# Four more exponential slots, one fc2 weight buffer and new instruction orders in a transformer layer (LayerNorm, causal attention, mixture of experts)

**Profile.** The page is one execution under the profiler, slowest core; times in us unless marked ns, Lnnn a source line. Parts: engine busy times, 40 slices in busy tenths (PEclk is TensorE's granted clock), DMA queues, the critical chain, the costliest instruction groups (busy, mean ns, idle before and its releaser), DMA issues. The chain is left out here.

```text
span 2213.4 us, 44608 instructions
## 1 busy us (share of the span) xinstructions
PE 2055.4 (93%) x17544; PEld 1249.0 (56%) x17544; DVE 1691.3 (76%) x3186; ACT 1541.8 (70%) x3258; POOL 685.0 (31%) x638
## 2 busy tenths in 40 slices
PE   6938999999999999999999999999999999999437
PEld 4524566566656665565556665666566656665125
DVE  5446987878878887888888887888788878776453
ACT  3403778687887788777878777877877887887400
POOL 3066324133303231142304321333032311322762
PEclk9965999999999999999999999999999999999768
DMA  5793210022112221122203111221122111000544
GB/s 190 258 139 32 56 38 18 8 53 46 31 30 41 44 46 30 25 44 36 54 14 57 31 36 30 48 46 31 30 47 43 41 30 33 18 18 12 174 132 138
DMA packets 104240, 123.57 MB, mean 56 GB/s; under 512 B 44818, under 2 KB 80148, under 8 KB 102500
## 3 DMA queue, kind: packets, MB, share of 16 engines
q1 hardware_dynamic: 94948, 101.56, 20.6%
q0 software_dynamic: 9088, 19.22, 3.6%
HBM read 80.30 MB, written 39.92 MB: 54 GB/s over the span
## 5 line engine op out<-in xcount | busy, mean ns | idle before, releaser
L1223 DVE TENSOR_REDUCE part<-bank 128x1 f32<-128x512 f32 (+3 forms) x2304 | 1356.1, 640 | 318.1 <-PE bank L932 228.2
L783 ACT ACTIVATE zone<-bank 128x512 f32<-128x512 f32 (+3 forms) x2304 | 1156.1, 572 | 423.5 <-PE bank L954 252.9
L932 PE MATMUL bank<-k_op,q_op 48*128 48x512 f32 (+3 forms) x2304 | 834.8, 490 | 23.5 <-DMA k_op<-qk_d 16.3
L954 PE MATMUL bank<-q_op,k_op 50*128 50x512 f32 (+3 forms) x2304 | 816.3, 475 | 16.9 <-DMA q_op<-rows 16.9
L984 PE MATMUL bank<-zone,v_op 128*17 128x512 f32 (+3 forms) x4608 | 568.5, 567 | 3.9 <-ACT zone L783 3.4
L954 PEld LDWEIGHTS bank<-q_op,k_op 50*128 50x128 f32 x2304 | 352.1, 187 | 255.5 <-issue 112.8
L686 POOL TENSOR_TENSOR tanh<-tanh,zone 128x512 f32<-128x512 f32 x160 | 205.3, 1283 | 897.1 <-ACT tanh L804 896.8
L932 PEld LDWEIGHTS bank<-k_op,q_op 48*128 48x128 f32 x2304 | 354.1, 189 | 214.6 <-issue 110.5
L1016 PE MATMUL bank<-slab_xt,w_sb 64*128 64x256 f32 x2560 | 399.7, 381 | 0.1
L1030 PE MATMUL bank<-w_sb,zone 64*128 64x256 f32 x2560 | 395.3, 380 | 0.6 <-POOL zone L688 0.6
L1030 PEld LDWEIGHTS bank<-w_sb,zone 64*128 64x128 f32 x2560 | 289.1, 187 | 29.7 <-issue 7.0
(11 more groups left out here) (121 smaller groups left out, 1293.2 us busy)
## 6 DMA issues: line engine op xcount, KB each, us to landing
qk_d<-zone SPq DMA_DIRECT2D x16, 1024.0 KB, 5.4
q_op<-qk_d SPq DMA_DIRECT2D x48, 256.0 KB, 6.2
k_op<-qk_d SPq DMA_DIRECT2D x48, 256.0 KB, 6.1
y_d<-y_sb SPq DMA_DIRECT2D x40, 256.0 KB, 2.0
zone<-in_x SPq DMA_DIRECT2D x16, 512.0 KB, 6.5
w_sb<-in_w SPq DMA_DIRECT2D x32, 256.0 KB, 4.4
w_sb<-in_w SPq DMA_DIRECT2D x8, 1024.0 KB, 5.3
xn_d<-zone SPq DMA_DIRECT2D x8, 512.0 KB, 8.4
```

The lines of the kernel that those rows point to most:

```text
L783: s.activation(prob[:, k % P_SLOTS, off:], bank[plan.bank[x]][:, 0:CH - off], ACT.Exp).then_inc(s_done, 1)
L932: last = t.matmul(o[:, 0:w], q_[own, i * P:(i + 1) * P], km[own, j * CH:j * CH + w], start=True, stop=True)
L954: last = t.matmul(o[:, 0:CH - off], k_[own, b * P:(b + 1) * P], q[own, c * CH + off:(c + 1) * CH], start=True, stop=True)
L1223: v.tensor_reduce(part[:, h, i, j:j + 1], bank[plan.bank[x]][:, 0:w], AX.X, ALU.max).then_inc(m_free, 1)
```

**Old kernel.**

| what | us |
|---|---|
| median of 3 runs | 2214.56 (2213.94 to 2216.12) |
| the profiled execution, its own time | 2215.14 |
| its span | 2213.4 |
| TensorE busy | 2055.4 (93%) |
| VectorE busy | 1691.3 (76%) |
| ScalarE busy | 1541.8 (70%) |
| GpSimd busy | 685.0 (31%) |

**Task.**

```python
x  = query                                   # (1, 4096, 256) fp32
xn = layernorm(x)
# attention: 16 heads of 16, causal over 4096 tokens
q, k, v = split(xn @ in_proj_weight.T);  q = q / sqrt(16)
attn = softmax(q @ k.T + causal_mask) @ v;  attn = attn @ out_proj_weight
# experts: 8 experts, top 2, capacity 1280 slots each
gates, idx = top_k(softmax(xn @ wg), 2)      # slots beyond the capacity are dropped
h = silu(disp @ fc1_w + fc1_b)               # (8, 1280, 1024)
y = h @ fc2_w + fc2_b                        # (8, 1280, 256)
ffn = layernorm(xn + sum(gates * y[pos])) * gamma + beta
out = x + attn + ffn
```

**Change tried.**

`prob` gets 12 slots instead of 8, three V groups. The 8 KB per partition that this takes come from the fc2 weights, which now have one buffer instead of two: it is loaded at the start of each round, once the matmuls of the round before are done, on a semaphore of its own that the first Y step of the round waits for. `hid` and four buffers of the back part move up in `zone`. All three order strings are new; each has the same steps as before. Steps of V that follow one another directly are counted as one visit: a round of `ORDER` has 63 visits before and 53 after for its 72 V steps, `FIRST_ORDER` 63 and 59, `LAST_ORDER` 57 and 53. Runs of F steps in `ORDER` go from 136 to 145 (`FIRST_ORDER` 142 to 141, `LAST_ORDER` 135 to 141).

```diff
-P_SLOTS, GROUP = 8, 4
+P_SLOTS, GROUP = 12, 4
...
 ORDER = (
-    "S3S1M0M6S2S5M4F3M1S0M2S6M5VM4S1S2M3S0M5M6VM1M2S4F03S5M6FS1M4FS2M5FS6M1FS4M2FS5M6FM1M4FM2M5VGS6S1M4S2M5S0VO6VG"
+    "S1S6M2M4S0S5M1S3F6M2S0S5M4M3VS1S2M4M6S0M5M3VF12S4S0M6M5FS3FS4S6FM0M5S3FS4FM6S0S3FS5M4FM6GM0GVVVM3M5S4S6S0M1O2"
...
-W_LOADS = 16 * 7
+W_LOADS = 16 * 6
...
-        zone = sb("zone", [P, 16384])
+        zone = sb("zone", [P, 18432])
...
-        w2_sb = [sb(f"w2_sb{i}", [P, HC, D]) for i in range(2)]
+        w2_sb = sb("w2_sb", [P, HC, D])
...
-        hid = [view(12288 + i * 2048, 2048).rearrange("p (c t) -> p c t", c=HC) for i in range(2)]
+        hid = [view(14336 + i * 2048, 2048).rearrange("p (c t) -> p c t", c=HC) for i in range(2)]
...
-            for a in (0, 2048, 12288, 14336))
+            for a in (0, 2048, 14336, 16384))
...
+        w2_load = sem("w2_load")
...
-                out.append(load(w2_sb[par][:, :, :], w2[bass.ds(r, 1)].rearrange("o (c p) f -> p (o c) f", p=P), w_load[par]))
...
+            def load_w2(r):
+                sp.dma_start(w2_sb[:, :, :], w2[r:r + 1].rearrange("o (c p) f -> p (o c) f", p=P)).then_inc(w2_load, 16)
...
+                if r == 0:
+                    load_w2(0)
                 if r > 0:
 
                     sp.wait_ge(m_ready, r * N_M)
                     sp.wait_ge(s_ready, r * N_S)
                     sp.wait_ge(f_ready, r * N_F)
+                    load_w2(r)
                     sp.wait_ge(f_dve, r * SLABS)
...
                         if step == 0:
+                            if f == 0:
+                                pe.wait_ge(w2_load, 16 * (r + 1))
...
-                                            w2_sb[par][own, c8, :], start=c8 == 0, stop=c8 == HC - 1, skip_group_check=True)
+                                            w2_sb[own, c8, :], start=c8 == 0, stop=c8 == HC - 1, skip_group_check=True)
```

More of the change, by code:

```diff
@@ L64 @@
 FIRST_ORDER = (
[L65 to L79, removed]
+    "M0M1M2M3M4M5M6M0M1M2M3M4R5M6M0M1M2M3M4M5M6M0M1M2M3S4M5M6S0M1R4S2M0M3S5M6S2M1M5M4M2S0M3M6M1M0M5VM4M2M3M6S1S0S1"
@@ new lines @@
+    "S5M0S4S1M2M5VM3S4M6M1M0S2M4S5M3VM2S6M5S1S0R6S4M1S3S0M2M4S5S3M0M6M1VM2M5M3M4M0S6VS1S6M2S5S3M4M0O1M2S6S4S5M3M0V"
+    "S6M4S1M5M2M3VS6M0M1S4VS5M2M6S3M4M0VS1M5M2S3S6S4S1S3R0M6M5M4M2S1S0VM3M6S1M5M0VM4M2S1S3M6O5S0S1VM3M4M2S0S6S1M5M0"
+    "S3S6S4M1M2S3M5S6M0S4M1S3M2VS6M5S4M3M0S1VM2M6S5S4S1M3M0VS2M5S6M4M3M1S0S2M5S6S4M0VS3M2S1M6S4M5M0VM3R2M1M6S4S5S0V"
+    "M4M3M5M2F0M1M6O4VM3M5F20FM1M6FM4FM3FFM5FFF16M4FGM3FM5FM4GFM2M3FFM5FM0M4M2GF3M5M0S4M1S2GM5F03M4S2M1FFM5M6S4FS2"
+    "M1FS5M4FS6M2FS1M5FM4M6GVF21M5S4FM6FGM0FM5FM4M6FM0VM3S5S4FS6FS5M0FM4S3FS6FM0M5S3FS4M6FS0M3FM5M4VM6S0S3M5VS4M0S6"
@@ new lines @@
+    "M3S5FFS0S3M4VVS6M5S0F31FM2S4S6FS5M0FM2S4FS6M0FM5S2FS4M6FGM0M2VM5GM4S6S0R2F3O5VS4M1S2M6M0M5VS1S6F03FM4M5S2S1FF"
+    "S6S2S1S4VVFS5FM6S2M1FS4FS5GM6GM2VVM1M4F56M2S0FFS1M3S4FS0FM2M1S3FS4FS0M2FM3S1S4FFM0S2S1M3FM4FM0M2FS3M1VS4M0FS3"
+    "M2FFS1M4M0S3VVM2S1M3S5S6S4VS0S1M2M5F36FM4S0FM2S1FM5S0FS4M1S2FM0FFS5M4M1M2VGR0F5O4M1M2S3M0VGVM4S5F13S2M0FFS6M4"
+    "M0S5FS2S4FS6S0M5FS2FS4FM6GM5M0M2S4GVVVM6M5S1S4F02FFM3S6FM1S5FS4M6FM3S5S1FM4M6FS5S3FM1M4FS5S6FM1M3S4VS5M6FM1FM4"
+    "S3M5VS6M1M3FS4FS5FS6S1S4VS3M5S6M1S0S2VS4S3M5M6S1M0VVS2M4M5S3M6F10FS2S4FM3M5S6FS2FM4S3M6FM5S2FS4M3FM6GM2O5F4VM3"
@@ L80 @@
+    "M6GM1M2VVS5M3F46S1M0S2FM5M3FS1S0FS2FM5S1M3FS0S5M2M3FS1FS0S2GM3M5R1VVS0M3S2S5M1S4VM0S3M2F15M4FFM3M0M2FGS4S6FM3"
+    "M0FS4S6FM2M3S0S4FFM6M2M0FM3S4VVM6S2M4S0S3FFM2FS6S0M4FM3FS2M6FS0M4VS3M2M6S0VM1S5S4M3S2M0VS6S5M1S4S3M2R0VS6M1M2"
+    "S5S0M4VS3S6M1S5F20FM4M3S1FFM6M5S4S1FM3FS6S4FM5FM1M3M6VR4VGGS5M1S3S2O6M0S4S5M1VM3S2S6M4S0S5VM1S2M3M6F40M1S5FM3"
+    "S2M6FM5FM1S2FM3M6FS5FS2FS1S3M6M5VVS2M1M6S3FS5FM2FM1FS3M6M5FS2M1FS3M6FM5M2FS1S3VVM6S5S1S2S3M0VS4M6M5S1S0S2VVR3"
+    "R4O1"
 )
 ORDER = (
-    "S3S1M0M6S2S5M4F3M1S0M2S6M5VM4S1S2M3S0M5M6VM1M2S4F03S5M6FS1M4FS2M5FS6M1FS4M2FS5M6FM1M4FM2M5VGS6S1M4S2M5S0VO6VG"
@@ L83 @@
[L83 to L92, removed]
@@ L93 @@
-    "M0M5S1S3S2M6M4VM0S1S5M3M2S6VS4S1S0M3S5S6O2R4VS3M1M0S2M5S4S6VS3M1S2M0S4M5S6VS3S1S2M0S4M5VS6S3M0S1M5S2VM4S6S0S3"
-    "M1S5VS2S6S4M0S1M3VM5S2F06M3S4FS1FM5M2M4FM3M1M5S2VVM4S3S2M1FFM5M3S4FM2M1FS5S3M4FFFM2S5S1M3FM4FFM5M2S1VS3M4FS5S1"
-    "FS2M3VS4M5M1S2S0S6VM3M4S5S2S0S1VS6M3M5S4S2S0VVR1R6O4"
+    "S1S6M2M4S0S5M1S3F6M2S0S5M4M3VS1S2M4M6S0M5M3VF12S4S0M6M5FS3FS4S6FM0M5S3FS4FM6S0S3FS5M4FM6GM0GVVVM3M5S4S6S0M1O2"
+    "S3S4S5M6S0M1VF34M2S5FS6M0M1FFS2S5M6FM0S1FS2FM6M5S0S1FM2F6O0GVVF51GM2M0M6FFS3FS2FM0FS4S6M3FS2FM0GGM4VVS3M6M2S0"
@@ new lines @@
+    "F45FFS6M1S2M3FS0FM6M1S2FS0S3VVFM2S6FS0S3FM1M6M2FS0FS3FS1S0M6FS2M3FS1FFS6S0S3M2M1VVS6S0S4M5M3S2VS1F65S0M4S3FS2"
+    "M1FM0S4FS3M2FM1S4FS0M3FFM2GM4GM1M0VO3R2S4S6S1M0VS3M5S2S4S0M6F1M3M5M2M4M6S0VVVF35S1M0S2M4FS6FS1FS0FM2M4S6S1FFS0"
+    "FM2M6GM4M1VVGF02M6S3FM4S1S5FFM3M6S1FS4FS5S3M1FM6FFS4M5S1M3S6VFFS4M5M1FS6FS3FM4M5S6FFS1S3M4M6VVM5S1S3S0M2S4O6R1"
+    "VS5M3M2S0S4M6VS1M5S3F02M4FS6M1M5M4S3FFM1S6S5M3FFM4M6S1S5FS3FGM1M4F5M3M6VM1GM4M0M3VVS6M1F54M0FM3S2M1FS6FS0M2S3F"
+    "S1M6FS0FS2FM3M6M1M0GVGVF23M6M5S1FFM0M4S6FS1M5FS0M6FM4S1FM5S0FM6S1M4FS0S5FM1M6FFM0M4S5VFS1M6S0M5FS4FFS1M6M0S5S4"
@@ new lines @@
+    "VVS1S5M2S3M4S6VS0M1F52S3M4FS6M0FM1S3FS4M6FS0M3FM1S4FS6M0FGM3M4F1O6R0GVVVF34S5M6M0FS1FM2S5FS6M1M0S2FS5S1FS6M0S2"
+    "FFM5GM1M6M0M2VVGF51S3M6FS0M4M2FS3S6FM0FM4S3M2M6VFS0FM3S4M2FS6M0FS3M2S4FM6FM0S3FM2S4FS6M3FM0S4M2FM6FM3S4VVS0S2"
+    "M6S4S1M5VM3S0S6S2M4S5VM1M0S3S6F42S5FM1FM3S0S6FFS5M1M0FM3S6FFGM5M1S6M0VVGM3M5S1M4S6S0VM3S2O5S1S6M4S0S3M2VM1M5S6"
+    "S4F02S3FS1S6FM5FM4M3M1FM5M6FS4M3M1FS5FFM6M4S3M5M1VVR3FS6FM4S5M1FS3FM6S4M5FM1M3FS6S5FM4S1VM3S6S5M1M0S2VM4S6S3S5"
+    "S2M1S0S6VS3M4VM5S1S2M0M6S4S3VM5M1S0S2M6M4S5M3S1VS0M6S2M4M5S1O3M0M6M4S2S5S1VS3S2M0M5M1S6VS4M3S2S0M6M5VM1S4S3S2"
@@ L96 @@
+    "R6M0M5M4S1S6S3VM2S0M1S5S6S3VS0M4S5M2M6S1VM3S0S4M5M2S1M6M3S5S0VM4M2S1S6M5S3VS0M4S1M2S6M5S3M4M0M2VM1S5S6M4S3M0V"
+    "S2M5S1M6M3S4VS0S2M5M1S6S4VR3M0S5M2M6S1M4S3S5VVR0O1R3"
 )
 LAST_ORDER = (
-    "M0S1S2S3M4S5M6F0M1M2S4M3S6S5M1VS2S3M0S4M1M6VM5S2M3S0F14S6FM5M2FM3FM0S6FS5S2VS3S6M0M5FS2FS3FM0M6M2M5VVGM3M0GS6"
-    "S1F25FS4S6S3FS1S0M4O6VS3M1M4S0FM6FFS3S1M0M4FS6FM3M0M1GM4F6GO3VVS0M2F14FM6S3FS2S5FS0M6FM3FS2M5M6FS0FS3M2M5VGGV"
-    "M0S6F32S5M1FFS0FS4M1S6M5FM0M4FS6FS1S5VVS6M0FM1S5S4FS0FM6S5FS1M4S6S0FM5M4VS1S6M5S0VM4S1FM5M6S0FS1FM4S5M0FS6VVS1"
@@ L101 @@
[L101 to L109, removed]
+    "S0M1S2S3M4S5M6F1M0S2M4M3VM6S5S0S4F31S2S5M6M0M4VS2FM6S5M0S4FFS2S6M5FS0M4FS2FS5M6S4FS0M2GO5GVVM6M4S0S2S5S3VM1S6"
@@ new lines @@
+    "S0M2S5M4VM3F16M2FS0S4M5FFS3S2FM0FS5M4S3FM2FM0M5O4GF3VVM2GS0M5S1F43FM2FS5S6FM0FS2M1FS5FM0M6S2FM1M5VVGM0GS2S6M1"
+    "F45FS3FM0S2S1M6FS3FS0FS2M1S6FS3M0FS2M6M1FFM3M0S2FM6M1FM3M2VVS0FM6S1M3FS2FS0M6S1FS3S2VS0M6S1S3VM2S4M5M0S6S1VS3"
+    "S4M2F65M1FM0FS3M2M4FS1FM0S3M2S4FM1FS0M3FGM2M4F1R0O3VVM2S6S4M0GM3M1VF26M4M0S3FS1S5FM4S3S0FS1S5FM3S4S0S1VVS5M4F"
+    "M3S0FS1FS4M5M0O3GGVVM1S4M5F02S3FS6FM1S4S5M3FFM6M1S4FS3M5FFS6M4S1M3VM5M6M1S4VS3M5FM4S6FS1M3FM5S6FM4S1FS3M6FM5M1"
+    "S4FM3FS6S5S1M4VVR3M6S5M0S2F14FS3M5FM6S2FFM0S3S5M2FS6FS0FM3M5M2M6GVVM0GS3S5S1S2F6M4M0S3M5M1VVM2M4M0F56S3S1FFS2"
@@ new lines @@
+    "S3FM4M1S0FS2FS3S4FM0M1S2FGO3VM4S0M2M1M3S5VVGM0S4M5F21FM3FM6S4S0M5FFS3S4FS6M0S5FFM3M4FM0FS6S5M3FFFM4M0S6S5S3VV"
+    "S4S6S0M5M3FFFS4S5M6S0S3VVS4M5S0M1F23FS6M4S5FS0S1FFM6S4M5FS0FM1FM6M4F5R0VGVM1M6F40M5FFM1M2GFS6FS5FS3M1M6S2FS5F"
+    "M1M6GGM3M2VVS5S1F64S3FM2M0S5FS1M3FS5M2FS0M1FM3S5FM2S0VM1S5S3FM0FM2FS1S5S3VVM0S2FS1M5FM3S0FM2S5S1FS0S3FM5M2FS1V"
+    "S0M5S3S1VM2S4M6S0M3S5VS1M4M2F06S5FM3S1FM4S5S2FM1M3FS5FS4M2M1FM5FM3GM2M4M1VVGM5S3S0S2O4S1M6S3M5VS0M2S4S1M6S3VS5"
+    "M0S2M4F61FM3M0FS5FM2M4S3FS5FS0S2S3VR4S5FS0S2S3VS4S5S0S2VVVFS3S4S5FS0FFS2S3S4FFS5FFS0S2FS3S4VS5S0S2S3VS1S6S4S5V"
@@ L110 @@
+    "S0S2S3VS1S6S4VS5S0S2S3S1VS6S4S5S0S2VS3VS1S6S4S5S0VO2S3S1S6S4S5S0VS2S3S1S6VS4S5S0S2VS3S1VS6S4S5VS0S2S3VVO1"
 )
```

**Outcome.** The kernel now needs 1.3% more time.

| | before | after |
|---|---|---|
| median of 4 runs, us | 2215.11 (2213.94 to 2216.12) | 2242.24 (2239.86 to 2247.29) |
| ratio | | 1.0126, 95% interval 1.0106 to 1.0145 |
| profiled execution, us; its span | 2215.14; 2213.4 | 2240.82; 2238.8 |

The account below looks back on a forecast made before the run. It took TensorE to bound the rounds: 68 V visits saved at 0.3 us, some 20 us, less 4 us for about 59 more F runs, gave about 16 us less, so 2198 us, range 2186 to 2213.

Parts of the forecast that it names:

- TensorE bounds the rounds: In the rounds TensorE is busy 237.79 of 240 us, 278.26 of 280 and 258.62 of 260, at clock 0.99 to 1.00.
- A merged V visit saves 0.3 us: Middle and outer rounds: 0.3 us on TensorE for each visit saved; 68 visits, worth some 20 us.
- an added run of expert steps costs up to 0.1: About 59 more runs of F steps, 0 to 0.1 us each: 0 to 6 us lost, taken as 4.
- 0.14 on the V step's own side: A single V step holds TensorE 0.99 us, a pair 1.84, so a merged pair saves about 0.14 us.
- counts of the score matmuls between two visits: Around V steps: four score matmuls take 0.66 us, six take 0.88, so 0.22 us for a further pair.
- fixed 0.2 us for a stretch between visits: Each stretch of score matmuls between V visits costs TensorE some 0.2 us fixed.
- The sum of 16 us: Whole kernel: 20 us saved on V visits less 4 for added F runs, about 16 us less.
- The single fc2 buffer and the slots cost nothing: Load starts with the round, some 25 expert steps before the first Y; slots remove hardly any wait, only allow merging.
- TensorE's largest wait was 5.8 us in all: Kernel before: TensorE's own largest wait totals 5.8 us, so the extra slots remove hardly any wait.
- The named way to the other side: In runs of two or three V steps VectorE and ScalarE fall behind, TensorE waits: about 2232 us; chance of slower 0.10.
- 40 us against 20 saved: Price of the slower case: 0.5 us of waiting for each of some 80 longer V runs, against the visits' saving.

**Why the prediction was wrong.**

**The main cause.** The new orders save TensorE time, but they bring two kinds of wait that the old ones didn't have, and a stretch at half clock can follow each of them. With both kinds taken out of the middle rounds, and the 12 slots, the single buffer and the merged V visits kept, the kernel took 2189.5 us, against 2241.25 us for the changed kernel on the same chip and 2215.09 us for the kernel before. In the traces rounds 1 to 6 take 1436.0 us in the changed kernel and 1391.2 without the waits: 44.8 us, of which 22.6 are idle time (30.1 against 7.5) and 22.2 busy time (1405.9 against 1383.8), the same instructions at a lower clock. The gain is there too: 1391.2 against 1410.2 us before, 19.0 us. So the account of the six rounds is 19 us saved and 45 us lost, 26 us slower, about the 27 us between the changed kernel's first median (2242.24) and that of the kernel before (2215.11). That the six rounds alone come so near is in part luck: in the same two traces what lies ahead of them is 5.6 us longer after the change, and what lies behind the last round 6.1 us shorter.

**TensorE bounds the rounds: right.** It is busy 1401.6 of 1410.2 us in rounds 1 to 6 before, and their length changed with its idle time, its clock and its packing.

**A merged V visit saves 0.3 us, an added run of expert steps costs up to 0.1: near in the middle rounds, and not isolated.** A middle round has ten V visits fewer and nine runs of expert steps more, and at full clock TensorE's busy time in it fell from 233.23 to 230.19 us, 3.0 us. In rounds 1 to 6 the V steps alone are busy 411.3 us instead of 423.6, 12.4 us less for 60 visits, or 0.2 us for each; the prediction had put 0.14 on the V step's own side. (Its counts of the score matmuls between two visits are of trace records, two to a matmul; its fixed 0.2 us for a stretch between visits comes out the same.) The rest of the 19.0 us lies in the other steps, and as the whole order is new, no run splits it between visits and expert runs. The last round gained nothing, though it too has four visits fewer: 213.4 and 213.3 us up to its last pair of V steps, with TensorE busy 1.2 us longer. The sum of 16 us was too small for the kernel without the waits, which is 25.6 us faster than before. Its trace spans 26.9 us less, 19.0 of them in rounds 1 to 6 and 6.0 behind the last round, where the prediction had no term.

**The single fc2 buffer and the slots cost nothing: right.** With the old orders and the new slots and buffer the kernel took 2214.9 us, 0.9999 of before.

**No term for new waits: the step that failed.** The prediction's sum had two terms, V visits saved and expert runs added, and none for waits. It read from the kernel before that TensorE's largest wait was 5.8 us in all, and asked only whether the slots remove some of it. But the small waits belonged to the old order. A new order has waits of its own; here they and the clock behind them cost 45 us in rounds 1 to 6, and two kinds could be read in the new strings:

- The `VO3R2S4` in the middle order: an O step directly ahead of an R step, and an S step behind. The row maxima of a chunk reach the S steps through four small DMAs behind an R step. Before, the first S step of chunk 4 of the queries (counted from 0) came 150 steps after its R step (40.9 us from the copy of the rows), after the change 22 steps (9.0 us in one round, and TensorE stood still for 2.6 to 3.3 us in each middle round). The wait was lengthened by the O step directly ahead, which let SyncE issue two loads of 256 KB first. With only these two loads moved behind the row stores the S step came 5.7 us after the copy without a wait, and the kernel took 2215.93 us instead of 2242. The Trainium skill, page "DMA: Bandwidth & Descriptors", section "Queues, rings and completion order", states that each DMA engine consumes the descriptors of one ring in order; the trace agrees, in that the row stores land late behind loads that were issued 1 us earlier, at a DMA share of 0.93.
- The end of the middle order, `VVR0O1R3`, and its first step, `S1`. The string repeats from round to round. The last output transpose and the next round's first scores share bank 1, which VectorE frees after a reduce, a reciprocal and a multiplication. That costs 0.9 us of waiting at a seam, and with the two banks renumbered the kernel took 2226.76 us.

**The price of a wait: not foreseen.** Where the prediction priced waits at all, it counted a wait as its own length. Behind the waits the granted clock fell to 0.5 (1.2 GHz instead of 2.4) for 3.4 to 13.7 us, after TensorE had been at 1.00. In the changed kernel's middle rounds this cost as much again as the waits, 22.2 us against 22.6. Each kind alone, measured in rounds 1 to 6 against the kernel without both: with the waits at the seams alone, 5.2 us more idle time and 17.0 us more busy time; with the waits for the rows alone, 17.0 and 14.7. The two sum to 53.9 us and together they cost 44.8, as the seams bring different stretches from run to run: behind four of the five seams between middle rounds with the seam waits alone, behind two in the first trace of the changed kernel and three in the second. The stretches depend on the waits: without both kinds no stretch at half clock is left in rounds 2 to 7; with the seam waits alone they stand behind the seams, with the row waits alone behind the row waits. The Trainium skill, page "TensorE: Matmul & The Clock Gate", section "HAM oscillation — how this bites in real kernels", describes this for a matmul kernel that waits on DMAs: the work behind the wait starts at the throttled clock. The trace agrees in the main: at the six waits of 2.6 to 3.3 us for the row stores the granted clock fell between 1.0 us before and 1.6 us after TensorE went on.

**The named way to the other side: right in sign, wrong in cause.** It was that in runs of two or three V steps VectorE and ScalarE get no scores and fall behind. The kernel without the two waits has all these runs, and its TensorE is idle 7.5 us in six rounds, against 8.6 before; it is the fastest of all that ran. The price was off too: 40 us against 20 saved from 2214.56 gives 2235 us and not 2232, and the new orders hold 126 runs of two or three V steps, 48 more than the old, where it counted some 80.

**What stays open.** The six rounds explain 45 of the 52 us between the changed kernel and the one without waits. The rest lies mostly ahead of round 1 (7.4 us), in round 0, whose clock was at half until 240 us in one trace of the changed kernel and until 258 us in the other, and until 218 us in the one without waits, with the same instructions; the kernel before has such stretches there too, up to 217 us. Why they lasted longer was not tested, nor where the 6 us behind the last round come from. Nor was it settled which waits bring the clock down and which don't: in the kernel before with its R step moved late, waits of 2.4 us were followed by a half-speed stretch in three rounds of six, and the waits of 1.0 us that the kernel before has in each middle round by none.

**What to carry to other kernels.**

When an order of work is replaced by another, the waits of the old one say nothing of the new one: go through each producer and consumer that meet over a DMA or a bank, count what stands between them, and look at what the same queue is asked to issue just ahead, and at the seam where the order meets itself in the next round. On an engine that is 99% busy a wait of 1 to 3 us can cost more than its length, as the clock behind it may fall, and the price is a range: here the idle time that waits added cost 1.2 times its length (R step moved late in the old order), 1.9 times (waits for the rows alone) and 4.3 times (seam waits alone). When a change with a sound gain comes out slower, look for the new waits first: here two small edits turned 1.2% slower into 1.1% faster.

**What the runs showed of the hardware.**

- Waits of 0.9 us at the seams, between short transposes with little other work for TensorE, were followed by up to 13.7 us at half clock in some rounds and by none in others of the same run: the changed kernel's first trace has a stretch of 13.7 us behind the seam at 686 us and none behind those at 929 and 1167 us.
- Four row stores of 2 KB each took 2.5 us to issue. Issued ahead of the loads, they let TensorE start within 2.7 us of the last issue (748.8 against 746.1); issued behind two loads of 256 KB they let it start only after 5.2 us (760.8 against 755.6).
- Not every wait lowers the clock: the six waits of 1.0 us in the middle rounds of the kernel before were followed by no stretch at half clock.
- The profile's releaser can be the wrong one: the seam's wait was put down to the row DMA, and it went away with a change of two bank numbers alone.
